# Relation tiles of a graph layer multiplied into four open output banks

## The edit

Each cut relation tile is multiplied at once into four output banks (3 to 6), which stay open until the eighth tile, so that only four relation tiles are kept in place of eight per half. `rel_tiles` and the new `add_out` alternate on TensorE. G is kept for both halves, the jobs' banks are given by a table, and the order in which banks are drained is a list of its own, beside the order in which they are filled. The mask's negation (for layer 1) is split into quarters of a half. One value product and one projection of layer 1 move to an earlier place. VectorE's and ScalarE's lists follow the new order. The core of the diff:

```diff
@@ -56,7 +55,7 @@
 HALF_BANK = (COLS, 2)
 HALF_SUMS = (0, 1)
 
-TURN_AT = 6
+RELS = 4
 PARTS = 3
 NRING = 3
 ADJ = 2
...
 
 
 def bank(name):
...
 
...
+def drained_at(name):
+
+    return DRAINS[name] + 1
+
+
+def last_in_bank(name):
+
+    return [other for other in JOBS[:INDEX[name]] if BANKS[other] == BANKS[name]][-1:]
...
@@ -192,14 +232,14 @@
 
 
 
-        pt, nr, rel, xT, v0l, k1, G, _, x1Tb = overlay(
+        pt, nr, rel, G, xT, v0l, k1, _, x1Tb = overlay(
             2 * HPG * T * GQ + NRING * N,
             [("pt", [P, 2, HPG, T, GQ], F32), ("nr", [P, NRING, N], F32)],
-            [("rel", [P, 2, T, HALF], F32R),
+            [("rel", [P, 2, RELS, HALF], F32R),
+             ("G", [P, 2, 2, C, HALF], F32R),
              ("xT", [P, 2, C, N], F32R),
              ("v0l", [P, T, D], F32R),
-             ("k1", [P, 2, N], F32),
-             ("G", [P, 2, C, HALF], F32R)],
+             ("k1", [P, 2, N], F32)],
 
             [("before_x1Tb", [P, 2 * T * HALF], F32), ("x1Tb", [P, 2, C, HALF], F32R)])
...
@@ -604,18 +643,20 @@
                     last = mm(PS[:, COLS, t:t + 1], sums[:, t * P:(t + 1) * P], ones[:], start=True, stop=True)
                 last.then_inc(cols_ready, 1)
 
-            def out_tiles(h):
-
+            def add_out(h, m):
+
+                pe.wait_ge(rel_cut, h * T + m + 1)
+                if h == 0 and m in (0, TH, TH + 2):
+                    wait_drained(("v0", (1, 2, 3)[m // 2 - (m > 0)]))
+                slot = (h * T + m) % RELS
                 for t in range(TH):
-                    to = start_job(("out", h, t))
-                    for m in range(T):
-                        if t == 0:
-                            pe.wait_ge(rel_cut, h * T + m + 1)
-                        last = three_passes(to[:, 0:D], lambda r: rel[:, r, m, t * P:(t + 1) * P],
-                                            lambda k: v0[k][:, m, :], m == 0, m == T - 1)
-                    last.then_inc(bank_filled, 1)
-                    if t == 0:
-                        norm_columns(h)
+                    to = start_job(("out", h, t)) if m == 0 else PS[:, bank(("out", h, t))]
+                    last = three_passes(to[:, 0:D], lambda r: rel[:, r, slot, t * P:(t + 1) * P],
+                                        lambda k: v0[k][:, m, :], m == 0, m == T - 1)
+                    if m == T - 1:
+                        last.then_inc(bank_filled, 1)
+                if m < T - 1:
+                    last.then_inc(rel_used, 1)
 
             def turn_x1(h):
 
@@ -658,22 +699,44 @@
                     last.then_inc(bank_filled, 1)
 
 
-            rel_tiles(0, range(T))
-            project_g(1)
-            wait_drained(("v0", T // 2 - 1))
-            out_tiles(0)
-            rel_tiles(1, range(TURN_AT))
+            rel_tiles(0, (0,))
+            values0((2,))
+            rel_tiles(0, (1,))
+            values0((3,))
+            add_out(0, 0)
+            for m in range(2, T):
+                if m == T - 1:
+                    project_g(1)
+                rel_tiles(0, (m,))
+                add_out(0, m - 1)
+            rel_tiles(1, (0,))
+            add_out(0, T - 1)
+            norm_columns(0)
+            rel_tiles(1, (1, 2))
+            add_out(1, 0)
+            rel_tiles(1, (3,))
+            add_out(1, 1)
+            rel_tiles(1, (4,))
+            add_out(1, 2)
+            rel_tiles(1, (5,))
+            add_out(1, 3)
             turn_x1(0)
-            rel_tiles(1, range(TURN_AT, T))
+            rel_tiles(1, (6,))
+            add_out(1, 4)
 
             pe.wait_ge(w1_high, 3)
             pe.wait_ge(w1_low, 3)
-            project_qk(0, (0, 1))
-            out_tiles(1)
+            project_qk(0, (0,))
+            rel_tiles(1, (7,))
+            add_out(1, 5)
+            project_qk(0, (1,))
+            add_out(1, 6)
+            norm_columns(1)
+            add_out(1, 7)
             project_qk(0, (2,))
-            values(0, (0,))
+            values(0, (0, 1))
+            project_qk(0, (3,))
             turn_x1(1)
-            values(0, (1,))
             project_qk(1, (0, 1))
             values(1, (0, 1))
             project_qk(1, (2,))
...
             def rel_high(h, tiles):
 
                 for m in tiles:
                     i = h * T + m
-                    act.wait_ge(drained, 1 + done(("rel", h, m)))
-                    act.activation(rel[:, 0, m, :], rf[:, i % RF], ACT.Copy).then_inc(high, 1)
+                    act.wait_ge(drained, 1 + drained_at(("rel", h, m)))
+                    if i >= RELS:
+                        h0, m0 = divmod(i - RELS, T)
+                        if m0 < T - 1:
+                            act.wait_ge(rel_used, h0 * ADDS + m0 + 1)
+                        else:
+                            act.wait_ge(bank_filled, done(("out", h0, TH - 1)))
+                    act.activation(rel[:, 0, i % RELS, :], rf[:, i % RF], ACT.Copy).then_inc(high, 1)
                     if i >= SQ:
                         h0, m0 = divmod(i - SQ, T)
                         act.wait_ge(sums_added, h0 * ADDS + max(m0, 1))
                     act.activation(sq[:, i % SQ], rf[:, i % RF], ACT.Square).then_inc(squared, 1)
 
-            def negate_mask(h):
-
-                cols = slice(h * HALF, (h + 1) * HALF)
-                act.wait_ge(drained, 1 + done(("rel", h, T - 1)))
-                act.activation(negmask[:, :, cols], negmask[:, :, cols], ACT.Identity,
+            def negate_mask(h, k):
+
+                cols, tiles = slice(h * HALF, (h + 1) * HALF), slice(2 * k, 2 * k + 2)
+                act.wait_ge(drained, 1 + drained_at(("rel", h, T - 1)))
+                act.activation(negmask[:, tiles, cols], negmask[:, tiles, cols], ACT.Identity,
                                bias=maskc[:], scale=-MASK).then_inc(mask_ready, 1)
 
             def high_x1T(h):
...
+            negate_mask(0, 1)
+            rel_high(1, (4,))
+            negate_mask(0, 2)
+            rel_high(1, (5,))
             high_x1T(0)
-            rel_high(1, range(TURN_AT, T))
+            rel_high(1, (6,))
+            negate_mask(0, 3)
             high_qk(0, (0,))
+            rel_high(1, (7,))
             high_qk(0, (1,))
-            negate_mask(1)
+            negate_mask(1, 0)
+            negate_mask(1, 1)
             high_qk(0, (2,))
+            negate_mask(1, 2)
+            negate_mask(1, 3)
+            high_qk(0, (3,))
             high_x1T(1)
             high_qk(1, (0, 1, 2))
 
...
-            def residual(h):
-
-                dve.wait_ge(rnorm_ready, h + 1)
-                dve.wait_ge(x_in, 16)
-                for i in range(TH):
+            def residual(h, tiles):
+
...
@@ -1084,23 +1162,56 @@
 
 
             mask_rel(0)
+            low_v0((2,))
+            mask_rel(1)
+            cut_rel(0)
+            low_v0((3,))
+            for i in range(2, T - 1):
+                mask_rel(i)
+                cut_rel(i - 1)
             for m in range(C):
-                low_half(G[:, 1, m, :], G[:, 0, m, :], ("G", 1, m))
+                low_half(G[:, 1, 1, m, :], G[:, 1, 0, m, :], ("G", 1, m))
+            mask_rel(7)
+            cut_rel(6)
+            mask_rel(8)
+            cut_rel(7)
+            cut_rel(8)
             norm_out(0)
-            residual(0)
-            mask_rel(1)
-            cut(0, (0, 1))
+            residual(0, range(TH))
+            mask_rel(9)
+            mask_rel(10)
+            cut_rel(9)
+            moments(0, (0,))
+            mask_rel(11)
+            cut_rel(10)
+            moments(0, (1, 2, 3))
+            mask_rel(12)
+            cut_rel(11)
+            mask_rel(13)
+            cut_rel(12)
+            normalise((2, 3))
+            cut_rel(13)
+            low_x1T(0)
+            mask_rel(14)
+            cut_rel(14)
+            cut(0, (0,))
+            mask_rel(15)
+            cut_rel(15)
+            cut(0, (1,))
             norm_out(1)
-            residual(1)
+            for i in range(TH):
+                residual(1, (i,))
+                moments(1, (i,))
             normalise(range(TH, T - 1))
             normalise([T - 1])
             cut(0, (2,))
             add_bv(0, (0,))
             low_x1T(1)
             add_bv(0, (1,))
+            cut(0, (3,))
             cut(1, (0, 1))
 
-            dve.wait_ge(mask_ready, 2)
+            dve.wait_ge(mask_ready, T)
             add_bv(1, (0, 1))
 
...
             mask_scores(1)
-            cut(0, (3,))
```

More of the change, by code:

```diff
@@ L47 @@
 QSCALE = -1.0 / float(np.sqrt(np.float32(HD)))
-RING = 6
 SUMS, COLS = 6, 7
@@ L75, in job_list, with drain_list @@
     jobs += [("G", 0, m) for m in range(C)]
-    jobs += [("v0", p) for p in range(T // 4, T // 2)]
-    jobs += [("rel", 0, m) for m in range(T)]
+    jobs += [("rel", 0, 0), ("v0", 2), ("rel", 0, 1), ("v0", 3)]
+    jobs += [("rel", 0, m) for m in range(2, T - 1)]
     jobs += [("G", 1, m) for m in range(C)]
+    jobs += [("rel", 0, T - 1), ("rel", 1, 0)]
     jobs += [("out", 0, t) for t in range(TH)]
```

(169 more changed lines are left out.)

## What the kernel has to compute

```python
# layer 0
q = x @ Wq.T;  k = x @ Wk.T;  v = x @ Wv.T
rel = einsum('bnd,bmd->bnm', q, k) * adj.T            # adj is 0 or 1, 1024 x 1024
rel = rel / norm(rel, axis=2)                         # one factor for each row n
x = layernorm(x + einsum('bnm,bmd->bnd', rel, v))
# layer 1: 8 heads of 32
scores = q1 @ k1.T / sqrt(32) + (1 - adj) * -1e9
x = layernorm(x + softmax(scores) @ v1 @ Wo + bo)
```

## The kernel as it stood

| what | value |
|---|---|
| times of two executions | 241.32 and 263.72 us, median 252.52 |
| profiled execution | 241.11 us |
| span of its slowest core (7) | 238.9 us (all cores 235.7 to 238.9) |
| granted TensorE clock | 0.988 to 0.998 of full speed |
| busy: TensorE, VectorE, ScalarE, GpSimd | 92%, 77%, 67%, 31% of the span |

### One profiled run, no edit

The page is one execution under the profiler, slowest core; times in us unless marked ns, Lnnn a source line. Parts: engine busy times, 40 slices in busy tenths (PEclk is TensorE's granted clock), DMA queues, the critical chain, the costliest instruction groups (busy, mean ns, idle before and its releaser), DMA issues.

```text
span 238.9 us, 4717 instructions; the slowest of 8 cores (235.7 to 238.9 us)
## 1 busy us (share of the span) xinstructions
PE 221.0 (92%) x1774; PEld 168.7 (71%) x1774; DVE 183.0 (77%) x322; ACT 159.1 (67%) x277; POOL 74.4 (31%) x91
## 2 busy tenths in 40 slices
PE   4599999998799999889999999999999999999991
PEld 2398889986599898566676766666766766667770
DVE  0467996379954766999899789889897978996854
ACT  2436777045590224999998988979889977976610
POOL 8100596057360750006031031050220310471262
PEclk9999999999999999999999999999999999999999
DMA  4899950000013424871011010010010100001012
GB/s 134 259 294 315 296 110 3 3 0 0 0 35 99 100 56 102 204 170 55 4 38 30 0 52 16 18 46 8 27 38 4 44 25 0 0 10 39 0 47 88
DMA packets 14501, 16.55 MB, mean 69 GB/s; under 512 B 2960, under 2 KB 11152, under 8 KB 14480
## 3 DMA queue, kind: packets, MB, share of 16 engines
q1 hardware_dynamic: 14480, 16.26, 24.9%
HBM read 8.39 MB, written 1.05 MB: 40 GB/s over the span
## 4 chain that ended last, share of the span: by engine, by line
PE 70%; DVE 13%; POOL 5%; ACT 4%; issue 3%; DMA 3%; SPq 1%; POOLq 0%; DVEq 0%
PE PS L705 22%; PE PS L545 18%; PE PS L719 12%; PE PS L693 10%; POOL QO L441 5%; DVE nr L1113 4%; PE PS L643 3%; DMA xTin<-in_xT 3%; DVE rel L1014 2%; PE PS L739 2%; DVE pt L1198 2%; ACT nr L911 2%; PE PS L565 1%; PE PS L604 1%; DVE rf L1022 1%
## 5 line engine op out<-in xcount | busy, mean ns | idle before, releaser
L1113 DVE CUSTOM_DVE_ANT_0 nr<-PS,negmask 128x1024 f32<-128x1024 f32 x64 | 77.8, 1218 | 3.1 <-issue 2.3
L911 ACT ACTIVATE nr<-nr,least 128x1024 f32<-128x1024 f32 x64 | 73.5, 1148 | 3.9 <-DVE least L1113 3.1
L705 PE MATMUL PS<-ident,nr 128*128 128x128 f32 x512 | 70.9, 279 | 3.3 <-DVE pt L1198 1.3
L705 PEld LDWEIGHTS PS<-ident,nr 128*128 128x128 f32 x512 | 54.7, 141 | 27.1 <-issue 19.5
L941 ACT ACTIVATE pt<-PS 128x512 f32<-128x512 f32 x64 | 37.8, 591 | 13.7 <-PE PS L705 13.2
L1198 DVE COPY pt<-PS 128x512 f32<-128x512 f32 x56 | 38.6, 688 | 10.6 <-PE PS L705 10.5
L693 PE MATMUL PS<-KS,QS 128*128 128x512 f32 x128 | 45.1, 434 | 0.0
L479 POOL TENSOR_TENSOR rrow<-rowsum,minus 128x8 f32<-128x8 f32 (+1 forms) x8 | 12.5, 1562 | 87.7 <-ACT nr L911 87.7
L719 PE MATMUL PS<-pt,vs 128*32 128x256 f32 x448 | 30.2, 385 | 0.0
L869 ACT ACTIVATE rel<-rf 128x512 fp32r<-128x512 f32 x16 | 10.1, 632 | 20.8 <-DVE rf L1022 20.8
L545 PE MATMUL PS<-v0h,rel 128*128 128x256 f32 x128 | 23.8, 284 | 0.0
(11 more groups left out here) (101 smaller groups left out, 260.6 us busy)
## 6 DMA issues: line engine op xcount, KB each, us to landing
negmask<-in_adj SPq DMA_DIRECT2D x4, 1024.0 KB, 12.9
KS<-k SPq DMA_DIRECT2D x16, 128.0 KB
KS<-k SPq DMA_DIRECT2D x24, 64.0 KB, 2.0
QS<-QO SPq DMA_DIRECT2D x48, 32.0 KB, 1.9
xTin<-in_xT SPq DMA_DIRECT2D x4, 256.0 KB, 7.0
xs<-in_x SPq DMA_DIRECT2D x1, 1024.0 KB, 15.2
QS<-qlo SPq DMA_DIRECT2D x24, 32.0 KB, 1.9
out<-x SPq DMA_DIRECT2D x3, 256.0 KB, 2.2
```

What stands on the lines that cost most here:

```text
L705: last = nc.tensor.transpose(PS[:, 4 + k, i * P:(i + 1) * P], nr[:, u % NRING, t * P:(t + 1) * P], ident[:])
L911: act.activation(nr[:, u % NRING], nr[:, u % NRING], ACT.Exp, bias=least[:, u:u + 1], scale=-1.0, accum_out=rowsum[:, u:u + 1]).then_inc(p ...
L1113: v.tensor_tensor_reduce(out=nr[:, u % NRING], in0=PS[:, k:k + 2].rearrange("p k n -> p (k n)"), in1=negmask[:, q0 // P + qi], scale=1.0, ...
```

## Measured

The edit cost 6.2% of the run time.

| | before | after |
|---|---|---|
| executions | 241.32 us (263.72 us left out) | 256.20 and 256.52 us |
| profiled execution, span of its slowest core | 241.11, 238.9 us | 256.52, 254.3 us |
| TensorE busy, share of the span | 92% | 87% |

The kernel is slower: the ratio after to before is 1.0625, with a 95% interval of 1.0572 to 1.0678. One execution of the kernel before (263.72 us, which also lifts the median shown there to 252.52 us) and one in the last experiment (261.40 us) were disturbed; the ratios and medians here are taken without them.

What follows compares the result with a forecast made beforehand. The prediction took TensorE to bound the first layer's output phases. A close 12 us later, 2 us more before the transposes and 2.8 us given back made 241.3 plus 11, so 252 us, range 245.5 to 257.5.

Steps and rivals of the forecast that it cites:

- this loop at 4.5 us a tile: First half: product 1.41, mask 0.68, cut 1.11 and add 1.40 run in series, 4.5 us a tile with overlap.
- the 2.8 us to be given back by work moved ahead: Layer 1's work: one value product and one projection moved ahead give back 2.8 us.
- Close of the layer's second half: End of the first layer's second half: it closes at 91 us instead of 79, 12 us later.
- Residual and moments behind the last bank: Before the transposes: four banks close almost together, so this work piles up, 2 us more than the 3.2 us before.
- spare time of TensorE in the relation phase: Relation phase of a half: product 1.41 us against VectorE's mask 0.68 and cut 1.11; output passes fill the gaps.

Runs made afterwards that it cites:

- the last experiment: Changed kernel with VectorE cutting before masking in the first half, plus one layer-1 value product put back behind the second transposes: 245.15 us, ratio to before 1.0135.

## Looking back

### Why the kernel became slower, and where the forecast was right and wrong

**The main cause is a loop tied by the order of two lists.** In the first half TensorE computes relation tile m, then adds tile m-1; VectorE masks tile m, then cuts tile m-1; the add needs that cut. So each tile runs product, mask, cut and add in series: 3.10 us of passes, 0.69 of mask, 0.61 of cut and 0.17 between them, 4.57 us a tile in the trace, where the passes alone take 2.8. TensorE waited 10.7 us for cuts, and the first half's adds ended at 64.0 us instead of about 48.2. With nothing changed but the order of cut and mask on VectorE, the kernel fell from 256.4 to 245.9 us; with nothing changed but adding tile m-2 instead of m-1 on TensorE, to 244.7 us. Two different ways of untying the same loop gave back 10.5 and 11.6 us of some 15 lost: that is shown. The forecast named this loop at 4.5 us a tile, and so was right in its direction and its mechanism.

**The step that failed is the size of the sum's terms, above all the 2.8 us to be given back by work moved ahead, which gave 0.8.** The forecast put 11 us on 241.3 us (and not on the median of 252.52 us in the table before); 15 were measured, 256.36 us, inside the stated range of 245.5 to 257.5. Of the terms, on the slowest core of each profile:

- *Close of the layer's second half, put 12 us later:* 13.2 (92.1 against 78.9). The loop was sized well at 4.5 us a turn, partly by luck, as its errors cancelled: the cut was put at 1.11 us and took 0.61 on the chain, while product and add took 3.10 us a turn instead of 2.81, in turns that now begin and end with a wait, and 0.17 us between the pieces came on top.
- *Residual and moments behind the last bank, put at 2 us:* 3.0. Before, each output bank closed 24 passes (2.8 us) after the one before it, and residual and moments of three tiles were done by then. With four open banks all close within the last add, and the inverse norm comes at the same moment; VectorE then needs 0.85 us a tile in a row. The transposes followed the last add by 6.2 us instead of 3.2; both figures hold on all eight cores, and the 6.2 us also in the kernels with the loop untied. No run took this wait away by itself, so how much of it is the banks and how much the late norm is not shown.
- *One value product and one projection moved ahead, put at 2.8 us back:* 0.8, of which 0.35 lies between the second transposes and the first masked scores and 0.45 behind these. The value product (12 passes, 1.4 us) had filled TensorE's wait for the split of the transposed tiles; moved, it left that wait open (0.8 us of TensorE idle) and filled another, ahead of the transposes (0.4 us of idle instead of 1.8). With the value product alone put back, the stage took 10.94 us instead of 10.58, so moving it was worth 0.36 us. Moving work ahead gives back its whole length only where it did not stand in a wait of its engine. The projection was not tried alone.

The forecast's terms are 12 + 2 - 2.8 = 11.2 us, the measured ones 13.2 + 3.0 - 0.8 = 15.4 us, which is the difference of the spans.

**Why the fusion could not win much.** The forecast began from spare time of TensorE in the relation phase, one product of 1.41 us against 1.79 us of VectorE's work a tile. This premise failed in the first half: before the change TensorE was busy 29.62 of the 30 us from 20 to 50 us. The trace has it making relation tiles ahead of VectorE, and then G for the second half, while VectorE catches up. In the next 30 us it was busy 27.46. The Trainium skill, in "Perfetto Trace Analysis" under "Optimization Strategy", says that kernels whose most-contended engine changes over time may gain from interleaving these regimes. The trace bears this out in the second half alone, and by little: it became 2.6 us shorter (28.1 us against 30.7), but 1.4 of these are a relation tile that is now made before the first half ends.

Against the 2.9 us idle in these 60 us stands the 3.0 us longer row of residuals. The two kernels with the loop untied still measured 1.0% (tile m-2 added in place of m-1) and 1.45% (cut before mask) slower than before. In the profile of the first of them the median of the eight cores is 3.4 us longer than before (240.5 us against 237.1): the last add comes 1.2 us later, for a reason that no run separates, the transposes behind it another 3.0, and 0.8 are given back. That profile's slowest core had a lower granted clock from 20 to 50 us (0.94 against 1.00 before), but this is not the reason for the loss: cores 0 to 3 held 1.00 from the start to 110 us, and their spans of 239.2 to 241.4 us are still longer than the 235.7 to 238.9 us before.

### What to carry to other kernels

When two stages are fused with a lag, write the two engines' lists side by side and follow one tile round: if engine A issues product(m), add(m-1) and engine B issues mask(m), cut(m-1), the lag of one is spent, and everything runs in series. Either the older tile goes first on the second engine, or the lag is two. And before fusing, count the idle time of the engine that is to be filled, and ask what used to hide under outputs that closed one after another.

### What the runs showed of the hardware

A cut reads both of its inputs from SBUF, and it and GpSimd's additions of squares slow each other. VectorE's timeline before, then GpSimd's (start, length; the second line of GpSimd holds two additions):

```profile
25.21 0.68 DVE L1014 TENSOR_TENSOR rel<-rf,rel 128x512 fp32r<-128x512 f32 x1
...
26.57 0.68 DVE L1014 TENSOR_TENSOR rel<-rf,rel 128x512 fp32r<-128x512 f32 x1
...
27.93 1.03 DVE L1014 TENSOR_TENSOR rel<-rf,rel 128x512 fp32r<-128x512 f32 x1
28.89 0.68 DVE L1022 TENSOR_TENSOR rf<-PS,negmask 128x512 f32<-128x512 f32 x1
29.49 1.18 DVE L1014 TENSOR_TENSOR rel<-rf,rel 128x512 fp32r<-128x512 f32 x1
```

```profile
26.56 1.85 POOL L441 TENSOR_TENSOR QO<-sq 128x512 f32<-128x512 f32 x1 [19.90 <-ACT sq L873]
28.56 3.26 POOL L441 TENSOR_TENSOR QO<-QO,sq 128x512 f32<-128x512 f32 x2
```

Where the two start together, at 26.56 us, the cut keeps its 0.68 us and the addition takes 1.85. After that the cuts go up to 1.18 us; the mask, which reads one input from PSUM, stays at 0.68. In the changed kernel's first half GpSimd's additions fall into TensorE's passes, no longer beside the cuts: the cuts took 0.68 us and the additions about 1.30 instead of 1.56. The Trainium skill, in "SBUF — State Buffer" under "Who interferes with whom", says that a VectorE instruction with two SBUF inputs contends with a GpSimd instruction that reads SBUF; the trace agrees, with 0.68 against 1.18 us. In the tied loop the cut stands on the chain, so there the cheaper cut shortened every turn; this is one of the errors that cancelled in the forecast's 4.5 us. With the older tile cut first a tile took 2.82 to 2.85 us, as long as its passes, and the length of the cut no longer mattered.
